# Two heads of a chunked recurrence on 64 TensorE rows each, with the state's update ahead of the masked products

### What is the reference?

```python
z = cumlogsumexp(s);  g = exp(z_prev - z);  p = exp(s - z)
def step_k(hk, x):                                  # state 64 x 64 per head
    hk = hk * g_t[:, :, None, :] + k_t[..., None] * p_t[:, :, None, :]
    return hk, einsum('bhk,bhkm->bhm', q_t, hk)
okT = scan(step_k, ...);  pvT = softmax(okT)
def step_v(hv, x):                                  # state 64 x 128 per head
    hv = hv * g_t[..., None] + p_t[..., None] * v_t[:, :, None, :]
    return hv, einsum('bhm,bhmv->bhv', pv_t, hv)
ovT = scan(step_v, ...)
o = ovT * rsqrt(mean(ovT**2) + eps) * g_norm_weight * silu(g)
x = x + o @ Wo + experts(xn)                        # 64 experts, 8 for each token
```

### Which lines change?

Scores and state products become one product per head, on that head's 64 rows only. The two heads' scores go to two banks, and so do their outputs: `OUT` becomes a pair of banks, and the scores use the pair `G`, or in pairs 6 and 7 alternately `G` and the pair `GU`, `YB`. In each step the state products come first, then the state's update, then the masked products. The first scores of each phase wait until the last contents of both `G` banks have been taken.

```diff
+        two_banks = [ctx.enter_context(nc.psum_tensor(f"banks{i}", [P, 2, 512], F32)) for i in range(4)]
+        bank = [two_banks[i][:, j, :] for i in range(4) for j in range(2)]
         G = bank[0:2]
-        SC, OUT, ST = bank[2], bank[3], bank[4]
-        XT, GU, YB = bank[5], bank[6], bank[7]
+        OUT = two_banks[1]
+        ST, XT, GU, YB = bank[4:8]
...
-        def score_bank(pair, m):
-            return SC if pair.experts or m % 2 == 0 else XT
+        def score_banks(pair, m):
+            return two_banks[3] if pair.combine and m % 2 else two_banks[0]
...
+                def head(h):
+                    return slice(64 * h, 64 * h + 64)
                 def scores(m, lhs, rhs):
-                    before = m if pair.experts else m - 1
-                    if not (pair.first and before <= 0):
+                    before = m - 1 if pair.combine else m
+                    if before > 0:
                         pe.wait_ge(s_mask, pair.at(16, before))
-                    if m == 0 and pair.combine:
-                        pe.wait_ge(s_Te, E0)
-                    mm(score_bank(pair, m)[:, 0:2 * P], lhs, rhs, start=True, stop=True).then_inc(s_sc, 1)
+                    if m == 1 and pair.combine:
+                        pe.wait_ge(s_hs, E0 + 1)
+                        pe.wait_ge(s_ye, E0 + 1)
+                    for h in range(2):
+                        last = mm(score_banks(pair, m)[:, h, 0:P], lhs[head(h), :], rhs[head(h), h, :],
+                                  start=True, stop=True)
+                    last.then_inc(s_sc, 1)
...
+                for c in (TT - 2, TT - 1):
+                    pe.wait_ge(s_gA, pair.taken(pair.use("tr", c))[1])
                 sc_a(0)
...
+                for n in (pair.use("g", 2), pair.use("g", 3)):
+                    pe.wait_ge(s_gD, pair.taken(n)[1])
                 pe.wait_ge(s_eb, pair.at(1, 1))
...
                     out_free(8 + c)
-                    pe.wait_ge(s_mask, pair.at(16, c + 9))
                     if c:
                         pe.wait_ge(s_stc, pair.at(14, 7 + c))
-                    for h in range(2):
-                        o = OUT[:, h * P:(h + 1) * P]
-                        last = mm(o, masked[:, c % 2, h * P:(h + 1) * P], v_sb[:, c, h * P:(h + 1) * P],
-                                  start=True, stop=c == 0)
-                        if c:
-                            last = mm(o, pbd[:, c, h, :], sv_sb[:, h * P:(h + 1) * P], start=False, stop=True)
-                    last.then_inc(s_out, 1)
+                        for h in range(2):
+                            mm(OUT[:, h, 0:P], pbd[head(h), c, h, :], sv_sb[head(h), h * P:(h + 1) * P],
+                               start=True, stop=False)
                     if c < TT - 1:
                         mm(ST[:, 0:D], ker[:, c, 1, :], v_sb[:, c, :], start=c == 0, stop=True,
                            skip_group_check=True).then_inc(s_st, 1)
+                    pe.wait_ge(s_mask, pair.at(16, c + 9))
+                    for h in range(2):
+                        last = mm(OUT[:, h, 0:P], masked[:, c % 2, h * P:(h + 1) * P], v_sb[:, c, h * P:(h + 1) * P],
+                                  start=c == 0, stop=True)
+                    last.then_inc(s_out, 1)
```

More of the change, by code:

```diff
@@ L131, in sem @@
             return ctx.enter_context(nc.semaphore(name))
-        bank = [ctx.enter_context(nc.psum_tensor(f"bank{i}", [P, 512], F32)) for i in range(8)]
+        two_banks = [ctx.enter_context(nc.psum_tensor(f"banks{i}", [P, 2, 512], F32)) for i in range(4)]
+        bank = [two_banks[i][:, j, :] for i in range(4) for j in range(2)]
         G = bank[0:2]
-        SC, OUT, ST = bank[2], bank[3], bank[4]
-        XT, GU, YB = bank[5], bank[6], bank[7]
+        OUT = two_banks[1]
+        ST, XT, GU, YB = bank[4:8]
         ident = sb("ident", P)
@@ L764, in body @@
                     out_free(c)
-                    pe.wait_ge(s_mask, pair.at(16, c + 1))
-                    who, value = pair.taken(pair.use("tr", c))
-                    pe.wait_ge(s_gA, value)
                     if c:
                         pe.wait_ge(s_stc, pair.at(14, c))
-                    for h in range(2):
-                        o = OUT[:, h * 64:(h + 1) * 64]
-                        last = mm(o, masked[:, c % 2, h * P:(h + 1) * P], ker[:, c, 1, h * 64:(h + 1) * 64],
-                                  start=True, stop=c == 0)
-                        if c:
-                            last = mm(o, qbd[:, c, h, :], sk_sb[:, h * 64:(h + 1) * 64], start=False, stop=True)
-                    last.then_inc(s_out, 1)
+                        for h in range(2):
+                            mm(OUT[:, h, 0:64], qbd[head(h), c, h, :], sk_sb[head(h), h * 64:(h + 1) * 64],
+                               start=True, stop=False)
                     if c < TT - 1:
@@ L779, in body @@
                            skip_group_check=True).then_inc(s_st, 1)
+                    pe.wait_ge(s_mask, pair.at(16, c + 1))
+                    for h in range(2):
+                        last = mm(OUT[:, h, 0:64], masked[:, c % 2, h * P:(h + 1) * P], ker[:, c, 1, h * 64:(h + 1) * 64],
+                                  start=c == 0, stop=True)
+                    last.then_inc(s_out, 1)
                     expert_back(c)
@@ L1169, in body @@
                         act.wait_ge(s_on, pair.at(1, 0))
-                    copy(o_sb[:, c, :], OUT[:, 0:D])
-                    A(ok[:, c, :], OUT[:, 0:P], ACT.Square, accum_out=ss[:, 2 * c:2 * c + 1])
-                    A(th_rows[:, c, :], OUT[:, P:2 * P], ACT.Square,
+                    copy(o_sb[:, c, :].rearrange("p (h v) -> p h v", h=2), OUT[:, :, 0:P])
+                    A(ok[:, c, :], OUT[:, 0, 0:P], ACT.Square, accum_out=ss[:, 2 * c:2 * c + 1])
+                    A(th_rows[:, c, :], OUT[:, 1, 0:P], ACT.Square,
                       accum_out=ss[:, 2 * c + 1:2 * c + 2]).then_inc(s_oA, 1)
@@ L1483, in mask @@
                         dve.wait_ge(s_out, pair.at(16, m - 1))
-                    V.tensor_tensor(masked[:, m % 2, :], score_bank(pair, m)[:, 0:2 * P],
-                                    causal[:].rearrange("p a b -> p (a b)"), ALU.mult).then_inc(s_mask, 1)
+                    V.tensor_tensor(masked[:, m % 2, :].rearrange("p (h t) -> p h t", h=2), score_banks(pair, m)[:, :, 0:P],
+                                    causal[:], ALU.mult).then_inc(s_mask, 1)
                 def expert_back(s):
@@ L1508, in body @@
                     dve.wait_ge(s_out, pair.at(16, c + 1))
-                    V.tensor_tensor(ok[:, c, :], OUT[:, 0:P], ker[:, c, 2, :], ALU.mult).then_inc(s_okD, 1)
+                    V.tensor_tensor(ok[:, c, :].rearrange("p (h m) -> p h m", h=2), OUT[:, :, 0:64],
+                                    ker[:, c, 2, :].rearrange("p (h m) -> p h m", h=2), ALU.mult).then_inc(s_okD, 1)
                     expert_back(c)
```

### What does the profiler show before the change?

How to read it: one execution, slowest core, us unless ns; L and a number is a source line. 1 busy time by engine, 2 the same in 40 slices (tenths; PEclk the granted TensorE clock), 3 DMA queues, 4 the chain that set the end, 5 groups by cost and what they waited for, 6 DMA issues and landing times.

```text
span 1103.9 us, 16510 instructions
## 1 busy us (share of the span) xinstructions
PE 955.6 (87%) x5540; PEld 818.4 (74%) x5540; DVE 693.6 (63%) x1413; ACT 390.4 (35%) x1135; POOL 413.9 (37%) x387
## 2 busy tenths in 40 slices
PE   3878798999899999989998997787659689999997
PEld 3656686888798788968887875565448578887786
DVE  5778666545554554466455566666466867655687
ACT  2334421443243234324432431330325545553221
POOL 3100540343145024404531075375120576662770
PEclk9988988999999899999999998998868689999999
DMA  5000130562165036405531332122056146685441
GB/s 194 34 1 11 40 90 1 147 185 84 33 185 174 26 92 187 137 1 161 181 103 33 101 116 70 45 71 74 0 211 262 52 144 181 183 150 120 141 141 39
DMA packets 63333, 115.91 MB, mean 105 GB/s; under 512 B 9489, under 2 KB 36242, under 8 KB 63250
## 3 DMA queue, kind: packets, MB, share of 16 engines
q1 hardware_dynamic: 47890, 77.06, 21.4%
q0 software_dynamic: 15360, 37.77, 13.5%
HBM read 88.57 MB, written 26.22 MB: 104 GB/s over the span
## 4 chain that ended last, share of the span: by engine, by line
PE 68%; DVE 18%; issue 5%; ACT 4%; DMA 2%; POOL 2%; DVEq 0%; POOLq 0%; ACTq 0%
PE bank L620 13%; PE bank L674 8%; PE bank L707 6%; PE bank L682 5%; PE bank L1013 5%; PE bank L730 4%; PE bank L870 3%; PE bank L1026 3%; PE bank L772 2%; PE bank L845 2%; PE bank L696 2%; DVE pbd L1549 2%; PE bank L775 2%; PE bank L848 2%; PE bank L851 2%
## 5 line engine op out<-in xcount | busy, mean ns | idle before, releaser
L485 POOL DMA_INDIRECT room<-xn_rows,idx x128 | 120.0, 938 | 352.1 <-PE bank L664 296.8
L568 POOL DMA_INDIRECT xn<-xn_rows,row_of x80 | 86.2, 1078 | 42.8 <-PE bank L1003 28.6
L674 PE MATMUL bank<-xgT,room 128*128 128x192 f32 x512 | 97.2, 335 | 0.0
L674 PEld LDWEIGHTS bank<-xgT,room 128*128 128x128 f32 x512 | 90.0, 196 | 5.1
L1484 DVE TENSOR_TENSOR masked<-bank,causal 128x256 f32<-128x256 f32 x128 | 53.5, 420 | 60.4 <-PE bank L730 60.0
L492 POOL DMA_INDIRECT room<-y_rows,row_i x64 | 64.9, 1015 | 35.6 <-issue 20.8
L1162 ACT ACTIVATE th<-bank 128x512 f32<-128x512 f32 x32 | 19.1, 598 | 156.3 <-PE bank L620 156.3
L1013 PE MATMUL bank<-wres,room 128*128 x320 | 67.7, 335 | 5.6 <-ACT room L1260 5.6
L1440 DVE COPY y_sb<-bank 96x512 f32<-96x512 f32 x64 | 43.9, 687 | 41.0 <-PE bank L682 41.0
L682 PE MATMUL bank<-room,hT_s 128*96 128x256 f32 x256 | 67.2, 386 | 0.3 <-DVE hT_s L1435 0.3
L845 PE MATMUL bank<-v_sb,masked 128*128 128x128 f32 x256 | 50.9, 286 | 19.1 <-DVE masked L1484 13.6
(11 more groups left out here) (297 smaller groups left out, 2549.5 us busy)
## 6 DMA issues: line engine op xcount, KB each, us to landing
room<-in_w SPq DMA_DIRECT2D x64, 384.0 KB, 3.8
y_rows<-y_sb SPq DMA_DIRECT2D x64, 192.0 KB, 2.2
wres<-in_w SPq DMA_DIRECT2D x4, 2560.0 KB, 19.6
y_rows<-room SPq DMA_DIRECT2D x80, 128.0 KB, 2.7
wvg_sb<-in_wvg SPq DMA_DIRECT2D x8, 512.0 KB, 5.9
wqks_sb<-in_wqks SPq DMA_DIRECT2D x8, 384.0 KB, 5.7
wst<-in_wsw SPq DMA_DIRECT2D x8, 384.0 KB, 3.2
xn_rows<-xn SPq DMA_DIRECT2D x2, 1024.0 KB, 11.6
```

The source lines that it names most:

```text
L485: g.indirect_dma_start(xg[0:HC, n % RING, h, :], None, xn_rows, bass.IndirectOffsetOnAxis(ap=idx[0:HC, 2 * n + h:2 * n + h + 1], axis=0)). ...
L568: g.indirect_dma_start(bx[:, n % RX, :], None, xn_rows1, bass.IndirectOffsetOnAxis(ap=row_of[:, n:n + 1], axis=0)).then_inc(s_bx[n % RX], 16)
L674: last = mm(GU[:, gu * CAP:(gu + 1) * CAP], wex[:, n % RING, w:w + P], xgT[:, n % 2, k, :], start=k == 0, stop=k == KD - 1)
```

### How fast was the old version?

| | before |
|---|---|
| median of 3 runs | 1099.83 us (1094.55 to 1112.63) |
| the profiled execution | 1105.66 us, its span 1103.9 us |
| mean granted TensorE clock | 0.938 of full speed |
| TensorE matmul busy | 955.6 us (87%) |
| TensorE weight load busy | 818.4 us (74%) |
| VectorE busy | 693.6 us (63%) |
| ScalarE busy | 390.4 us (35%) |
| GpSimd busy | 413.9 us (37%) |
| chain that ended last | TensorE 68%, VectorE 18%, issue 5%, ScalarE 4% |

### What was expected?

The prediction took TensorE, end to end in the five expert pairs, as the bound: 33 us won by side-by-side heads, less 8 for waits and 11 for switches, is 14 us less, 1086 us, range 1064 to 1116.

### What happened to the run time?

The kernel now needs 5.2% more time.

The changed kernel took 1154.07 us (median; 1152.79 to 1155.75) against 1105.59 us for the kernel before on the same chip: 48.5 us more by the medians, ratio 1.0519 with a 95% interval of 1.0469 to 1.0569. (The ratios leave disturbed runs out, two of the kernel before here, so they need not equal the quotients of the medians; this one stands for some 57 us.) The prediction had forecast 1086 us.

A forecast was written before the change was run, and what follows sets the result against it.

The forecast's parts named there:

- 33 us from running two heads side by side: 80 expert steps, 70 with state products: scores fall from 0.46 to about 0.23 us, state products from 0.44 to about 0.22.
- The rival that the prediction named, heads that do not overlap: Score and state products: instructions stay 0.11 us each, nothing won, about 1119 us; slower outcome given chance 0.14.
- 11 us for the switches, 0.07 us each: Changes between 128-row and 64-row products on TensorE: 0.07 us each, 11 us given back in all.
- 8 us for the waits at the phase starts, 0.5 us each: First scores of sixteen phases wait for the last copy by ScalarE or the like on VectorE: 8 us given back.
- No gain counted in the two pairs that combine, and no cost: Pairs that combine results: path leaves TensorE for long stretches, update stands before the outputs; no gain counted, no cost priced.

### Why was the prediction wrong?

The main cause of the 48.5 us: stalls of TensorE at the starts of the phases, and a lower clock. Before the first scores of the sixteen phases TensorE now stands idle for 17.8 us in all, where it did not wait in the kernel before, and its granted clock stood at half for 256 us instead of 137, above all in the second phases of the last two pairs, which took 66.0 us instead of 48.2. Nothing made up for it, since the switches between 128 and 64 rows ate what the side-by-side products won. With the first scores of thirteen phases freed of their wait and the state's update put last again, both at once, the kernel took 1116.0 us instead of 1154.1. With nothing taken away and 32 products that nobody reads added in the second phases of the last two pairs, the clock there went from 0.53 to 1.00 and the kernel to 1137.8 us. Of the 50.1 us by which the profiled execution grew, 22.8 lie outside the phases, 17.7 in those two second phases, 9.3 in the eight first phases and 0.2 in the other second phases.

- **33 us from running two heads side by side.** The prediction put 0.45 us a step on this. Right: four 64-row instructions took 0.22 us where four of 128 rows had taken 0.44, and without the switch the scores would go from 0.46 to 0.22. The rival that the prediction named, heads that do not overlap, did not happen.
- **11 us for the switches, 0.07 us each.** This step failed. No run shows 0.07 us: the update behind 64-row products took 0.63 us instead of 0.43, and with 128-row products in the same places 0.43 again, so a switch costs 0.20 us. 160 of them make 32 us, which cancels the 33. An expert step of the second phase went from 4.28 to 4.21 us, not by 0.3. The Trainium skill's "TensorEngine Tiling (Array Packing)", section Tiling Modes, says that changing the tiling mode, not just the tile, drains the engine, and that different tiles run in parallel. This case's trace agrees with both, at 0.20 us a switch.
- **8 us for the waits at the phase starts, 0.5 us each.** Too small: TensorE's idle time there is 0.66 us at a first phase and 1.57 at a second one, 17.8 us in sum. The two waits added alone to the kernel before cost 10.5 us net (0.3 to 2.0% by the interval). In the changed kernel, freeing thirteen of the sixteen starts gave 21.5 us. There the clock behind the stall was often lower (first phase of pair 2: 25.5 us at 0.87, of pair 3: 22.2 us at 1.00, same work), and with the starts freed the first phases of pairs 2 to 5 all stood at full clock. The stall does not do this by itself: the kernel before with the waits alone kept its mean clock, 0.939 against 0.938, and with 128-row products in the changed kernel three of these four phases were at full clock too, that of pair 4 at 0.93.
- **No gain counted in the two pairs that combine, and no cost.** This step failed the most. The prediction saw that the update stands between the freed output bank and the outputs and gave that no price. It also took the path there to be away from TensorE for long, while the chain before left TensorE for 0.4 of the 2.47 us of a second-phase step. The two second phases went from 48.2 to 66.0 us. With 128-row products in the same order they took 50.6 us at 0.93, with the update last 44.8 us at 0.85, and with added work 47.7 us at full clock. So the loss there (18 us) is the clock: it needed both the 64-row products and the order to fall this far, and taking back either one was enough.
- **The granted clock** does not occur in the prediction. It read each term at full clock, though the page had slices at 0.6 to 0.8 and the mean was 0.938. In the second phases of the last two pairs the clock after the change was at half for 62 of the 66.0 us, and with added work at full clock they took 18.3 us less. The Trainium skill's "TensorE: Matmul & The Clock Gate", section Terms, puts the penalty of throttled time at that time multiplied by the share of the clock that is missing. For these two phases that would be an estimated 31 us; the measurement decides, and TensorE also waited there, 14.6 us.

The parts are not independent: rows of 128 again brought 20.8 us, free starts 21.5, the update last 12.3, and they sum to more than the 48.5 us. The clock in the second phases of the last two pairs came back with either of two edits, so both count the same time. Why the clock falls with the 64-row products is open: with 128-row products TensorE was busy for 33.9 of 50.6 us there, at 0.93, and with 64-row ones for 51.4 of 66.0 us, at 0.53. How much of the whole is clock and how much is waiting was shown only for those two phases. Pair 0 stays open: its first phase took 20.7 us at 0.67 after the change and 17.5 us at full clock before. It was 17.5 us with the waits alone, 23.0 us with 128-row products and 23.6 us with the update last, so none of the three explains it alone; and it took 23.2 us in the kernel with the added products, where nothing of this pair differs from the changed kernel, so 2.5 us between two kernels say nothing there. The first phase of pair 6 stays open too: 18.5 us at 0.78 instead of 15.2, 18.5 to 19.5 in every kernel with the new score banks, and 14.5 with the waits alone.

### What carries over to other kernels?

Splitting a product over row groups pays only if enough 64-row work is done between two switches: here a switch cost 0.20 us, twice a step, against 0.46 us won. Ask of every change to TensorE's waits, order and shapes what it does to the granted clock in that stretch, above all where TensorE is not busy throughout, and read the clock by stage, not only its mean. What stands between the freeing of an output bank and the last write to it is part of the loop: put work that nobody in the loop needs behind it.

### What did the runs show of the hardware?

- Row groups of 64 overlap in full precision: four instructions of 64x128 took 0.22 us, like two of 128 rows; entering and leaving the split cost 0.20 us each.
- A stage can stay near half clock (0.53) for 33 us while TensorE is busy for 25.7 of them, in steps of 4.14 us. The same loop with 128-row products, busy for 17.0 of 25.6 us, stood at 0.93, and filled with further products, busy for 22.8 of 24.5 us, at 1.00; a step then took 2.9 to 3.0 us.
- Adding 32 products to TensorE made the kernel 16.3 us faster.
